# An attention and feed-forward layer on one core: probability buffers, the places of projections, and who splits the weights when

## The chip, the cores and the metric

One core of one Trainium2 chip runs the whole program. The metric is the time of one execution in microseconds (us), the median of three runs. The engines are named as in the profile: PE is TensorE (PEld its weight load), DVE is VectorE, ACT is ScalarE, POOL is GpSimd, SP is SyncE, which only issues DMAs.

## The reference, cut to what matters

Sixteen batch elements, 512 rows of 512 features. First a conditioned transformer layer, then a rotation of each group of four features.

```python
emb = silu(sin_emb(timestep)) @ W_ada + b_ada
scale, shift = split(emb)
x = ln(src) * (1 + scale) + shift                     # (16, 512, 512)
q, k, v = heads(x @ Wq + bq), heads(x @ Wk + bk), heads(x @ Wv + bv)   # 16 heads of 32
scores = einsum(q / sqrt(32), k) + attention_bias     # bias (16, 16, 512, 512), f32, 268 MB
scores = where(src_mask, -inf, scores)
ctx = softmax(scores) @ v
x = x + (ctx @ Wo + bo)
h = ln(x) * g2 + beta2
x = x + gelu2(h @ W1 + b1) @ W2 + b2                  # W1 (512, 2048), gelu2(a) = a*sigmoid(1.702 a)
out = rotate_fours(x, theta, phi)
```

## The kernel before

**Attention.** A batch element is walked in 64 slots: slot 4j+i is head j (0 to 15), query tile i (0 to 3) of 128 rows. All engines run the same list of slots, each in its own program order, and meet at semaphores. Four heads are a group. In slot n

- PE scores tile n+6 (L776; head j+1 or j+2), does the projection matmuls that the table `spread` puts there (L716, L730), and turns the probabilities of key tile n with four transposes (L789) into one of two banks of `ps_probT`. Behind a group's last head PE also multiplies the turned probabilities by v (L759, 16 recorded matmuls for two key tiles) into `ps_ctx`; these stand ahead of the score of their slot.
- DVE copies the odd turned tiles out (L496), then adds the masked bias to the score of tile n+6 and takes its extreme, one fused pass (L917, called the reduce below), then does what `OUT_AT` puts in the slot: the low part of a q or k projection (L943), v (L938), or the modulated x in f32 (L932).
- ACT copies the even turned tiles out (L827), widens the row sums (L836) in slot 2 of a group, takes the exponential of tile n+6 (L853), the rounded x (`x_hi`, L846) and the high part of a projection (L864, placed by `HI_AT`).
- POOL adds the mask to the bias, two tiles at a time (L671), normalises x, and makes `x_lo` as x minus `x_hi` (L640) ahead of the masks 21, 22 (two of them) and 23.
- SP loads the bias (512 KB each) after the reduce that frees its buffer, and stores and stacks the q and k rows.

x for the next batch element is transposed in four parts ("x", 0 to 3) into `ps_fill`, which has two banks that all projections use in turn, in the order of `spread`: k2, q2, v2, v3, k3, q3, x0, x1, x2, x3, k4, q4, v4, k5, q5, v5. The first matmul of each waits until the one two places ahead has been read out. q4 and k4 use the new x: k4 takes one feature part in each of slots 36 to 39 and waits there for its `x_lo`.

**Feed-forward.** Eight passes p over pairs of batch elements. In each, 16 blocks of hidden columns are made in 8 steps s with seven products (Strassen style; L1368, order A11, S2, A12, S3, S1, A22, S4) over four banks of `ps_first`, combined by DVE (U2 L1819, U3 L1828, C22 L1835, C21 L1838, C12 L1842) and put through tanh (ACT L1472) and the gelu product (DVE L1721). S4 waits for C22. ACT rounds g (`split_g`, L1485), POOL makes the low part (L1607), and PE multiplies both by W2 (`onto_out`, L1388, 12 matmuls for each m). In pass 0 alone the weights are split as well: `make_sums` (POOL), `make_w1` (ACT L1494, DVE L1727), `make_w2` (ACT L1499, POOL L1625), stored to DRAM and reloaded in later passes. The second half of a pass runs `onto_out` for m = 0 to 15 and prepares the next pass between them: projections, transposes (L1421), and `split_columns`, in which ACT rounds (L1520) and DVE makes the low part (L1789). Entries 6 to 13 of `split_columns` read sums that DVE makes in `combine` (two threes of L1776, L1778, L1780); entry 6 waits for the first three, entry 7 for the second.

Of the kernel before, what the change touches and what calls it, by code (L numbers as in the profile page):

```python
# [31 lines left out]
P = 128  # L32
# [222 lines left out]
def attention_stage(nc, stage, x, steps, bias, theta, phi, mask, W_ada, b_ada, W_qkv, b_qkv, freqs, Wo, bo, bv, ident, mod,  # L255
# [5 lines left out]
    NT = S // P  # L261
# [42 lines left out]
    prob_last = sb("prob_last", [P, 2, NT // 2, S])  # L304
    probT = sb("probT", [P, GH, NT, S])
# [16 lines left out]
    def bank(name, n=1):  # L322
# [66 lines left out]
              (30, 1, [("x", 0)]), (32, 1, [("x", 1)]), (33, 1, [("x", 2)]), (35, 1, [("x", 3)]),  # L389
# [31 lines left out]
    HI_AT = {("k", 2): 7, ("q", 2): 9, ("k", 3): 25, ("q", 3): 29, ("k", 4): 39, ("q", 4): 43, ("k", 5): 55, ("q", 5): 59}  # L421
    OUT_AT = {("x", 0): 31, ("x", 1): 33, ("x", 2): 34, ("x", 3): 36, ("k", 2): 8, ("q", 2): 11, ("v", 2): 13, ("v", 3): 16, ("k", 3): 27, ("q", 3): 30,
# [53 lines left out]
    def probs(b, j, i):  # L476

        return prob_first[:, (H * b + j) % 3, i, :] if i < NT // 2 else prob_last[:, j % 2, i - NT // 2, :]

    def probs_before(b, j, i):  # L480

        return divmod(H * b + j - (3 if i < NT // 2 else 2), H)
# [54 lines left out]
    with nc.Block() as block:  # L537
# [138 lines left out]
        def _(pe):  # L676
# [57 lines left out]
            def body(mode, b):  # L734
# [11 lines left out]
                for j, i in slots(mode):  # L746
                    g, h = j // GH, j % GH
                    before = group_before(mode, b, g)
                    for kt in ((i - 1, i) if before is not None and h == 0 and i % 2 == 1 else ()):
# [31 lines left out]
                    if mode in WHOLE:  # L781
# [6 lines left out]
                        for tq in range(NT):  # L788
                            mm = pe.transpose(ps_probT[:, k % 2, tq * P:(tq + 1) * P],  # L789
                                              probs(b, j, tq)[:, i * P:(i + 1) * P], ident[:, :])  # L790
# [23 lines left out]
        def _(act):  # L814
            def body(mode, b):
# [6 lines left out]
                for j, i in slots(mode):  # L822
# [10 lines left out]
                    if (h, i) == (0, 2) and before is not None:  # L833
# [4 lines left out]
                            .then_inc(wide_done.sem, 1)  # L838
                    if mode != END:
# [9 lines left out]
                    t = score_tile(mode, b, j, i)  # L849
                    if t is not None:  # L850
                        tb, tj, ti = t
                        maxed.wait(act, tb, NT * tj + ti)
                        e = act.activation(probs(tb, tj, ti), probs(tb, tj, ti), ACT.Exp,  # L853
                                           bias=negmax[:, tj % 2, ti:ti + 1], scale=-1.0,
                                           accum_out=sums[:, (tj // GH) % 2, ti, tj % GH:tj % GH + 1])
                        e.then_inc(exped.sem, 1)
                    if mode != END:
# [12 lines left out]
        def _(dve):  # L870
# [14 lines left out]
            def body(mode, b):  # L885
# [10 lines left out]
                for j, i in slots(mode):  # L896
# [10 lines left out]
                    if t is not None:  # L907
# [9 lines left out]
                        dve.tensor_tensor_reduce(probs(tb, tj, ti), ps_score[:, (TL * tb + n) % NS, :],  # L917
# [73 lines left out]
def ffn_stage(nc, stage, W1, b1, W2, b2, g2, beta2, Wo, ident, rot, half_pow, ctx_dram, normal_dram, mod_dram,  # L991
# [156 lines left out]
    with nc.Block() as block:  # L1148

        @block.sync  # L1150
        def _(sp):
# [108 lines left out]
            def first(p):  # L1260
                ahead = p + 1 < NP
                for s in range(NS):
                    for n in range(NW):
                        r = (NS * p + s) * NW + n
                        load_w1(r + WR)
                        if p == 0 and n in (N_S3, NW - 1):
                            if s + 1 < NS:
                                for k in range(3) if n == N_S3 else range(3, NW):
                                    store_w1((s + 1) * NW + k)
                            else:  # L1270
                                load_w2(NF + (n == NW - 1))
                            m = 2 * s + (n == NW - 1)
                            store_w2(m)
                            load_raw_w2(m + 2)
                        if p > 0 and n in (N_S2, N_S3) and s > 0:
                            load_w2(2 * NF * p + 2 * (s - 1) + (n == N_S3) + VR)
# [13 lines left out]
            def second(p):  # L1290
                ahead = p + 1 < NP
                if p == 0:
                    for m in (NF - 2, NF - 1):
                        load_ctx(1, 1, m - NF + 2)
                        load_w2(m + VR)
# [169 lines left out]
        def _(act):  # L1465
# [78 lines left out]
            for p in range(NP):  # L1544
                ahead = p + 1 < NP
                for s in range(NS):
# [18 lines left out]
                    tanh(p, s, 0, I_C11)  # L1565
                    split_g(p, 0, 2 * s)
                    if p == 0:
                        make_w2(2 * s)
                    tanh(p, s, 1, I_U3)
# [4 lines left out]
                    if p == 0 and s + 1 < NS:  # L1574
# [351 lines left out]
```

## Time and profile before

| | |
|---|---|
| median of 3 runs | 3286.79 us (3285.18 to 3289.43) |
| the profiled execution | 3286.79 us, of which the profile's span is 3285.0 us |
| mean granted PE clock | 0.993 |
| PE busy | 3159.6 us, 96% of the span |
| DVE, POOL, ACT busy | 2141.5, 2015.2, 1859.9 us |
| attention | about 30 to 1655 us |
| feed-forward pass 0, steps | about 1725 to 1858 us |
| passes 0 to 7 to the end | 1858 to 3285 us |

Busy time is the time in which an engine's instructions were under way. In a row of instructions the first two figures are the start from the beginning of the span and the duration, and a bracket behind gives the idle time just before and what ended it. A PE matmul shows an end that is modelled, 0.39 us for 512 columns, while the next may start 0.23 us after it, so that PE loses somewhat more than the bracket shows.

### The profile page before, as it was taken

To read this page: it belongs to the slowest core of one execution; us is meant where nothing else is said; L and a number is where in the kernel's file an instruction comes from. 1 tells how busy PE (TensorE), PEld (TensorE's weight loads), DVE (VectorE), ACT (ScalarE), POOL (GpSimd) and SP (SyncE) were. 2 spreads that over 40 slices of the span, in tenths; PEclk is the share of its full clock that TensorE was granted. 3 is DMA by queue.
4 is the path that set the end of the run, shared out by engine and by line. 5 is a ranking of instruction groups with operands and counts; after the bars stand their busy time and mean duration, and the time that the engine had idled before them with its cause. 6 is when DMAs were issued, how large, how long until landed. Compare 5 with 4: busy or idle time off the path is not lost. (4 is left out here: it accounts for less than half of the span.)

```text
span 3285.0 us, 52375 instructions
## 1 busy us (share of the span) xinstructions
PE 3159.6 (96%) x16592; PEld 2373.3 (72%) x16592; DVE 2141.5 (65%) x4445; ACT 1859.9 (57%) x4041; POOL 2015.2 (61%) x1247
## 2 busy tenths in 40 slices
PE   5999999999999999999969999999999999999998
PEld 4777777777777777767638688787877868687787
DVE  3777778777777777877757654554645555464542
ACT  2777777777777777777725243342434434253443
POOL 3888888888878888878745633435333443434413
PEclk9999999999999999999989999999999999999999
DMA  5999999998999999998857677675767757586665
GB/s 188 263 267 272 261 274 279 263 265 270 261 271 267 268 261 264 275 270 261 259 157 269 211 246 222 188 254 180 256 205 221 243 185 247 181 261 207 200 204 166
DMA packets 440432, 785.15 MB, mean 239 GB/s; under 512 B 57024, under 2 KB 106176, under 8 KB 440160
## 3 DMA queue, kind: packets, MB, share of 16 engines
q1 hardware_dynamic: 440160, 781.82, 79.3%
q8 instruction: 135, 2.21, 0.3%
q14 instruction: 137, 1.12, 0.1%
HBM read 591.76 MB, written 89.19 MB: 207 GB/s over the span
## 5 line engine op out<-in xcount | busy, mean ns | idle before, releaser
L671 POOL TENSOR_TENSOR biasm<-biasm,maskb 128x1024 f32<-128x1024 f32 x512 | 1091.8, 2152 | 241.6 <-DMA biasm<-in_fside_Bx16xSxS_dram 238.4
L1388 PE MATMUL ps_out<-w_ring,g_hi 128*128 128x512 f32 x2048 | 678.7, 398 | 15.9 <-POOL w_ring L1625 7.9
L1368 PE MATMUL ps_first<-h_hi,w_ring 128*128 128x512 f32 x1792 | 553.4, 390 | 7.5 <-issue 7.4
L1607 POOL TENSOR_TENSOR g_lo<-g_now,g_hi 128x512 fp32r<-128x512 f32 x128 | 169.3, 1323 | 618.1 <-ACT g_hi L1485 618.1
L776 PE MATMUL ps_score<-k_rows,q_rows 96*128 96x512 f32 x1024 | 493.1, 482 | 3.7 <-issue 3.3
L1388 PEld LDWEIGHTS ps_out<-w_ring,g_hi 128*128 128x128 f32 x2048 | 385.6, 188 | 110.4 <-issue 30.8
L827 ACT ACTIVATE probT<-ps_probT 128x512 f32<-128x512 f32 x512 | 305.2, 596 | 239.6 <-PE ps_probT L789 162.2
L917 DVE CUSTOM_DVE_ANT_0 prob_first<-ps_score,biasm 128x512 f32<-128x512 f32 x512 | 346.9, 684 | 142.7 <-PE ps_score L776 104.0
L917 DVE CUSTOM_DVE_ANT_0 prob_last<-ps_score,biasm 128x512 f32<-128x512 f32 x512 | 346.5, 686 | 139.1 <-PE ps_score L776 109.6
L789 PE MATMUL ps_probT<-ident,prob_first 128*128 128x128 f32 x2048 | 392.9, 273 | 16.8 <-DVE probT L496 10.4
L1388 PE MATMUL ps_out<-w_ring,g_lo 128*128 128x512 f32 x1024 | 399.7, 390 | 0.0
L1368 PEld LDWEIGHTS ps_first<-h_hi,w_ring 128*128 128x128 f32 x1792 | 337.0, 188 | 78.5 <-issue 8.8
L853 ACT ACTIVATE prob_last<-prob_last,negmax 128x512 f32<-128x512 f32 x512 | 366.2, 717 | 47.3 <-DVE negmax L917 45.5
L853 ACT ACTIVATE prob_first<-prob_first,negmax 128x512 f32<-128x512 f32 x512 | 365.0, 716 | 47.1 <-DVE negmax L917 46.3
L789 PE MATMUL ps_probT<-ident,prob_last 128*128 128x128 f32 x2048 | 390.5, 272 | 0.0
L789 PEld LDWEIGHTS ps_probT<-ident,prob_first 128*128 128x128 f32 x2048 | 280.9, 140 | 143.8 <-DVE probT L496 20.4
L496 DVE COPY probT<-ps_probT 128x512 f32<-128x512 f32 x512 | 346.9, 678 | 41.2 <-PE ps_probT L789 38.1
L1368 PE MATMUL ps_first<-h_lo,w_ring 128*128 128x512 f32 x896 | 349.2, 390 | 0.0
L1472 ACT ACTIVATE tmp<-tmp 128x512 f32<-128x512 f32 x256 | 162.2, 634 | 248.3 <-DVE tmp L1835 150.0
L1607 POOL TENSOR_TENSOR g_lo<-g_later,g_hi 128x512 fp32r<-128x512 f32 x128 | 174.1, 1360 | 179.0 <-ACT g_hi L1485 178.9
L776 PEld LDWEIGHTS ps_score<-k_rows,q_rows 96*128 96x128 f32 x1024 | 194.3, 190 | 111.5 <-DVE negmax L917 93.7
L1485 ACT ACTIVATE g_hi<-g_later 128x512 fp32r<-128x512 f32 x128 | 80.6, 630 | 332.4 <-PE ps_out L1388 288.2
(159 smaller groups left out, 5606.8 us busy)
## 6 DMA issues: line engine op xcount, KB each, us to landing
biasm<-in_fside_Bx16xSxS_dram SPq DMA_DIRECT2D x512, 512.0 KB, 7.2
w_ring<-w_parts SPq DMA_DIRECT2D x240, 512.0 KB, 3.7
w_ring<-w_parts SPq DMA_DIRECT2D x392, 256.0 KB, 3.5
k_rows<-k_hi SPq DMA_DIRECT2D x512, 64.0 KB, 6.0
q_rows<-q_hi SPq DMA_DIRECT2D x512, 64.0 KB, 4.0
xn<-in_x_dram SPq DMA_DIRECT2D x16, 1024.0 KB, 8.0
normal_rows<-xn SPq DMA_DIRECT2D x16, 1024.0 KB, 9.2
k_rows<-k_lo SPq DMA_DIRECT2D x256, 64.0 KB, 5.6
```

The costliest lines, as they stand in the source:

```text
L496: copy(probT[:, j % GH, i, :], ps_probT[:, place["p", NT * j + i] % 2, :]).then_inc(done.sem, 1)
L671: pool.tensor_tensor(tile, tile, maskb[:, 2 * half:2 * half + 2, :], ALU.add).then_inc(masked.sem, 1)
L776: pe.matmul(ps_score[:, (TL * sb_ + n) % NS, :], stacked[0][sg % 2][:, sj % GH, si * P:(si + 1) * P], stacked[1][sg % 2][:, sj % GH, :], s ...
L789: mm = pe.transpose(ps_probT[:, k % 2, tq * P:(tq + 1) * P], probs(b, j, tq)[:, i * P:(i + 1) * P], ident[:, :])
L827: copy_out(act, 0, outT_act, lambda o, ps: act.activation(o, ps, ACT.Copy), mode, b, j, i)
L853: e = act.activation(probs(tb, tj, ti), probs(tb, tj, ti), ACT.Exp, bias=negmax[:, tj % 2, ti:ti + 1], scale=-1.0, accum_out=sums[:, (tj / ...
L917: dve.tensor_tensor_reduce(probs(tb, tj, ti), ps_score[:, (TL * tb + n) % NS, :], biasm[:, bias_place(tb, n // 2)[0], n % 2, :], -1.0, LOW ...
L1368: mm = pe.matmul(ps[:, BANK[n], :], w1r[:, place, w, cols], h[:, n, c, :], start=(c == 0 and k == 0 and not onto), stop=(c == 1 and k == 2 ...
L1388: mm = pe.matmul(ps_out[:, t, :], a[:, k % 2, cols], w2r[:, k % VR, w, :], start=(m == 0 and n == 0), stop=(m == NF - 1 and n == 2))
L1472: act.activation(tmp[:, I_TH[i % 2], :], tmp[:, at, :], ACT.Tanh, scale=SIGMOID_RATE / 2).then_inc(th_done.sem, 1)
L1485: act.activation(GHI[:, k % 2, :], src, ACT.Copy).then_inc(ghi_done.sem, 1)
L1607: pool.tensor_tensor(GLO[:, k % 2, :], src, GHI[:, k % 2, :].bitcast(F32), ALU.subtract).then_inc(glo_done.sem, 1)
```

## The change

Five edits. (1) The two halves of the probability buffer: `prob_first` had three places used in turn through all heads of all batch elements; now the places depend on the head alone, head 15 shares place 1 with head 13 and with head 1 of the next batch element. (2) The v products move from slots 1 and 3 of a group to slots 0 and 2. (3) The x parts move by one slot, and so do some of the places where results are read out; ACT takes the exponential of a slot ahead of `x_hi`. (4) In pass 0, `make_w1(s + 1, range(3, NW))` moves ahead on ACT and DVE, the second `make_w2` of a step moves up on ACT and POOL, and SP stores and loads W2 in the next step. (5) `split_columns` 6 to 13 on ACT move from m = 12 to 15 to m = 11 to 14.

```diff
+    buffer_of = [j % 3 for j in range(H - 1)] + [1]
-              (30, 1, [("x", 0)]), (32, 1, [("x", 1)]), (33, 1, [("x", 2)]), (35, 1, [("x", 3)]),
+              (31, 1, [("x", 0)]), (33, 1, [("x", 1)]), (34, 1, [("x", 2)]), (35, 1, [("x", 3)]),
-    HI_AT = {... ("q", 3): 29 ...}
-    OUT_AT = {("x", 0): 31, ("x", 1): 33, ("x", 2): 34, ("x", 3): 36, ("k", 2): 8, ... ("q", 3): 30,
+    HI_AT = {... ("q", 3): 30 ...}
+    OUT_AT = {("x", 0): 32, ("x", 1): 34, ("x", 2): 35, ("x", 3): 36, ("k", 2): 9, ... ("q", 3): 31,
-        return prob_first[:, (H * b + j) % 3, i, :] if i < NT // 2 else prob_last[:, j % 2, i - NT // 2, :]
+        return prob_first[:, buffer_of[j], i, :] if i < NT // 2 else prob_last[:, j % 2, i - NT // 2, :]
     def probs_before(b, j, i):
-        return divmod(H * b + j - (3 if i < NT // 2 else 2), H)
+        if i >= NT // 2:
+            return (b, j - 2) if j >= 2 else (b - 1, j + H - 2)
+        same = [k for k in range(H) if buffer_of[k] == buffer_of[j]]
+        k = same.index(j)
+        return (b, same[k - 1]) if k > 0 else (b - 1, same[-1])
 # PE, attention
-                    for kt in ((i - 1, i) if before is not None and h == 0 and i % 2 == 1 else ()):
+                    for kt in ((i, i + 1) if before is not None and h == 0 and i % 2 == 0 else ()):
 # ACT, attention: the exponential (maxed.wait ... exped.sem) now stands ahead of the block of ("x", n)
 # SP, pass 0
-                        if p == 0 and n in (N_S3, NW - 1):
-                            if s + 1 < NS:
-                                for k in range(3) if n == N_S3 else range(3, NW):
-                                    store_w1((s + 1) * NW + k)
+                        if p == 0 and n in (N_S3, NW - 1) and s + 1 < NS:
+                            for k in range(3) if n == N_S3 else range(3, NW):
+                                store_w1((s + 1) * NW + k)
+                        if n in (N_S2, N_S3) and s > 0:
+                            m = 2 * (s - 1) + (n == N_S3)
+                            if p == 0:
+                                store_w2(m)
+                                load_raw_w2(m + 2)
+                                load_w2(m - 1 + VR)
                             else:
-                                load_w2(NF + (n == NW - 1))
-                            m = 2 * s + (n == NW - 1)
-                            store_w2(m)
-                            load_raw_w2(m + 2)
-                        if p > 0 and n in (N_S2, N_S3) and s > 0:
-                            load_w2(2 * NF * p + 2 * (s - 1) + (n == N_S3) + VR)
+                                load_w2(2 * NF * p + m + VR)
 # ACT, pass 0
                     tanh(p, s, 0, I_C11)
+                    if p == 0 and s + 1 < NS:
+                        make_w1(s + 1, range(3, NW))
                     split_g(p, 0, 2 * s)
                     if p == 0:
                         make_w2(2 * s)
+                        make_w2(2 * s + 1)
                     tanh(p, s, 1, I_U3)
...
-                    if p == 0 and s + 1 < NS:
-                        make_w1(s + 1, range(3, NW))
                     split_g(p, 0, 2 * s + 1)
-                    if p == 0:
-                        make_w2(2 * s + 1)
 # ACT, second half of a pass
-                    if ahead and m in (12, 13, 14, 15):
-                        split_columns(p + 1, 6 + 2 * (m - 12))
-                        split_columns(p + 1, 7 + 2 * (m - 12))
+                    if ahead and m in (11, 12, 13, 14):
+                        split_columns(p + 1, 6 + 2 * (m - 11))
+                        split_columns(p + 1, 7 + 2 * (m - 11))
 # POOL, pass 0: make_w2(2 * s + 1) moves up behind make_w2(2 * s), ahead of split_g(p, 0, 2 * s + 1)
 # DVE, pass 0
                     gelu(p, s, 0, I_C11)
+                    if p == 0 and s + 1 < NS:
+                        make_w1(s + 1, range(3, NW))
...
                     gelu(p, s, 3, I_C12)
-                    if p == 0 and s + 1 < NS:
-                        make_w1(s + 1, range(3, NW))
```

## Rows read from the trace of the kernel before

**Rows 1.** Busy time by engine, PE clock, DMA share, one attention stretch.
```profile
610.00:710.00 100.00, 98.13 (x630) 72.11 (x629) 78.42 (x194) 76.68 (x182) 84.81 (x44) 1.00 1.00 269
```

**Rows 2.** Who waited: PE in attention, in pass 0, in passes 1 on.
```profile
PE ps_fill L730 <- POOL x_lo L640: 10.1, 10, 1.5
...
PE ps_out L1388 <- POOL w_ring L1625: 7.9, 3, 5.7
...
PE ps_out L1388 <- issue: 5.7, 7, 0.8
```

**Rows 3.** PE over slots 30 to 39 of batch element 6.
```profile
718.63 0.48 PE L776 MATMUL ps_score<-k_rows,q_rows 96*128 96x512 f32 x1
...
719.74 0.48 PE L776 MATMUL ps_score<-k_rows,q_rows 96*128 96x512 f32 x1
...
721.22 0.66 PE L716 MATMUL ps_fill<-ident,xn 128*128 128x128 f32 x4 [0.32 <-DVE q_lo L943]
...
724.10 0.50 PE L776 MATMUL ps_score<-k_rows,q_rows 96*128 96x512 f32 x1
...
735.78 0.50 PE L730 MATMUL ps_fill<-x_hi,wk_hi 128*128 128x512 f32 x1 [1.55 <-POOL x_lo L640]
```

**Rows 4.** DVE: the reduce of slot 33, the x read out at 34.
```profile
724.81 0.69 DVE L917 CUSTOM_DVE_ANT_0 prob_last<-ps_score,biasm 128x512 f32<-128x512 f32 x1 [1.11 <-PE ps_score L776]
...
727.92 0.81 DVE L932 TENSOR_SCALAR xf<-ps_fill,mod 128x512 f32<-128x512 f32 x1 [0.38 <-POOL x_lo L640]
```

**Rows 5.** ACT in slots 34 and 35: copy, widening, exponential, rounded x.
```profile
727.27 0.60 ACT L827 ACTIVATE probT<-ps_probT 128x512 f32<-128x512 f32 x1 [0.50 <-PE ps_ctx L759]
727.76 0.62 ACT L836 ACTIVATE rsum_wide<-sums 128x512 f32<-128x512 f32 x1
728.28 0.71 ACT L853 ACTIVATE prob_first<-prob_first,negmax 128x512 f32<-128x512 f32 x1
...
728.99 0.77 ACT L846 ACTIVATE x_hi<-ps_fill,mod 128x512 fp32r<-128x512 f32 x1
```

**Rows 6.** POOL: the fourth x_lo of the same batch element.
```profile
734.47 1.26 POOL L640 TENSOR_TENSOR x_lo<-mask_raw,x_hi 128x512 fp32r<-128x512 f32 x1
```

**Rows 7.** First matmul of v2 in slot 10; DVE's reduce of slot 9.
```profile
689.71 0.40 PE L730 MATMUL ps_fill<-wv_hi,x_hi 128*128 128x512 f32 x1
```
```profile
688.49 0.69 DVE L917 CUSTOM_DVE_ANT_0 prob_last<-ps_score,biasm 128x512 f32<-128x512 f32 x1
```

**Rows 8.** Slot 57's transposes on PE, same batch element.
```profile
763.05 0.38 PE L789 MATMUL ps_probT<-ident,prob_first 128*128 128x128 f32 x2
```

**Rows 9.** DVE in pass 0: two low parts of W1, POOL idle, then POOL busy.
```profile
1753.90 0.42 DVE L1727 TENSOR_TENSOR w_ring<-g_later,w_ring 128x256 fp32r<-128x256 f32 x1
...
1832.65 2.88 DVE L1727 TENSOR_TENSOR w_ring<-y_b,w_ring 128x256 fp32r<-128x256 f32 x2
```

**Rows 10.** DVE in step 4 of pass 0: the first gelu product and C22.
```profile
1790.81 1.18 DVE L1721 SCALAR_TENSOR_TENSOR g_now<-tmp 128x512 f32<-128x512 f32 x1
1793.06 0.75 DVE L1835 SCALAR_TENSOR_TENSOR tmp<-ps_first,b_col,tmp 128x512 f32<-128x512 f32 x1 [1.07 <-PE ps_first L1368]
```

**Rows 11.** PE in step 7 of pass 0: the longest wait and the matmul behind it.
```profile
1836.80 0.77 PE L1388 MATMUL ps_out<-w_ring,g_hi 128*128 128x512 f32 x1 [5.70 <-POOL w_ring L1625]
1837.36 0.63 PE L1388 MATMUL ps_out<-w_ring,g_lo 128*128 128x512 f32 x1
```

**Rows 12.** DMA issues of the page: size and median us from issue to landing.
```profile
w_ring<-w_parts SPq DMA_DIRECT2D x392, 256.0 KB, 3.5
```

**Rows 13.** Second half of pass 1: DVE, ACT and PE at m = 12, 13.
```profile
2115.79 1.67 DVE L1778 TENSOR_TENSOR tmp<-tmp 128x512 f32<-128x512 f32 x1
```
```profile
2114.42 0.63 ACT L1485 ACTIVATE g_hi<-g_later 128x512 fp32r<-128x512 f32 x1 [2.09 <-PE ps_out L1388]
...
2118.22 0.63 ACT L1520 ACTIVATE h_hi<-tmp 128x512 fp32r<-128x512 f32 x1 [2.39 <-DVE tmp L1780]
```
```profile
2120.82 0.47 PE L1388 MATMUL ps_out<-w_ring,g_hi 128*128 128x512 f32 x1 [0.83 <-issue]
```

More of the change, by code:

```diff
@@ L418, in attention_stage @@
     assert len(order) % 2 == 0 and len(qk_order) == 2 * NG
-    HI_AT = {("k", 2): 7, ("q", 2): 9, ("k", 3): 25, ("q", 3): 29, ("k", 4): 39, ("q", 4): 43, ("k", 5): 55, ("q", 5): 59}
-    OUT_AT = {("x", 0): 31, ("x", 1): 33, ("x", 2): 34, ("x", 3): 36, ("k", 2): 8, ("q", 2): 11, ("v", 2): 13, ("v", 3): 16, ("k", 3): 27, ("q", 3): 30,
+    HI_AT = {("k", 2): 7, ("q", 2): 9, ("k", 3): 25, ("q", 3): 30, ("k", 4): 39, ("q", 4): 43, ("k", 5): 55, ("q", 5): 59}
+    OUT_AT = {("x", 0): 32, ("x", 1): 34, ("x", 2): 35, ("x", 3): 36, ("k", 2): 9, ("q", 2): 11, ("v", 2): 13, ("v", 3): 16, ("k", 3): 27, ("q", 3): 31,
               ("k", 4): 41, ("q", 4): 45, ("v", 4): 48, ("k", 5): 57, ("q", 5): 61, ("v", 5): 65}
@@ L474, in score_tile, with probs @@
         return (b + 1, (n - TL) // NT, n % NT) if mode in AHEAD else None
-    def probs(b, j, i):
-        return prob_first[:, (H * b + j) % 3, i, :] if i < NT // 2 else prob_last[:, j % 2, i - NT // 2, :]
+    def probs(j, i):
+        return prob_first[:, buffer_of[j], i, :] if i < NT // 2 else prob_last[:, j % 2, i - NT // 2, :]
     def probs_before(b, j, i):
-        return divmod(H * b + j - (3 if i < NT // 2 else 2), H)
+        if i >= NT // 2:
[3 more added lines that the diff above has]
+        return (b, same[k - 1]) if k > 0 else (b - 1, same[-1])
     def bias_place(b, u):
@@ L789, in body @@
                             mm = pe.transpose(ps_probT[:, k % 2, tq * P:(tq + 1) * P],
-                                              probs(b, j, tq)[:, i * P:(i + 1) * P], ident[:, :])
+                                              probs(j, tq)[:, i * P:(i + 1) * P], ident[:, :])
                         mm.then_inc(turned.sem, 1)
@@ L838, in body @@
                             .then_inc(wide_done.sem, 1)
+                    t = score_tile(mode, b, j, i)
+                    if t is not None:
+                        tb, tj, ti = t
+                        maxed.wait(act, tb, NT * tj + ti)
+                        e = act.activation(probs(tj, ti), probs(tj, ti), ACT.Exp,
+                                           bias=negmax[:, tj % 2, ti:ti + 1], scale=-1.0,
+                                           accum_out=sums[:, (tj // GH) % 2, ti, tj % GH:tj % GH + 1])
+                        e.then_inc(exped.sem, 1)
                     if mode != END:
@@ L848, in body @@
                                 .then_inc(xh_done.sem, 1)
[L849 to L857, printed above, removed]
                         for f in [f for f in order if HI_AT.get(f) == slot and runs(mode, f)]:
@@ L916, in body @@
                         dve.sem_inc(dve_waited, 1)
-                        dve.tensor_tensor_reduce(probs(tb, tj, ti), ps_score[:, (TL * tb + n) % NS, :],
+                        dve.tensor_tensor_reduce(probs(tj, ti), ps_score[:, (TL * tb + n) % NS, :],
                                                  biasm[:, bias_place(tb, n // 2)[0], n % 2, :],
@@ L1292, in second @@
                 if p == 0:
+                    store_w2(NF - 2)
+                    load_w2(NF - 3 + VR)
+                    store_w2(NF - 1)
                     for m in (NF - 2, NF - 1):
@@ L1681, in _ @@
                         make_w2(2 * s)
+                        make_w2(2 * s + 1)
                     split_g(p, 0, 2 * s + 1)
-                    if p == 0:
-                        make_w2(2 * s + 1)
                 if ahead:
```

## The prediction

> **What bounds the kernel now.** I read the page first: PE is busy for 96% of the span, so a change counts only where it makes or removes a wait of PE. The windows by stage then show PE busy for 98 of every 100 us in attention, with the DMA engines near their limit [rows 1], so bias loads arrive late and POOL's chain is late with them. The waits of PE come next: in attention little, the largest sum being the 10.1 us in which k4's last part waits for `x_lo` [rows 2], and in passes 1 on a wait of 0.8 us once a pass. Last I read the timelines of PE, DVE, ACT and POOL side by side, slot by slot in batch element 6 and step by step in pass 0. There the reader is to see which instruction stands in front of which on an in-order engine. So few waits are left that little can be gained, and each new one costs its full length.
>
> **The edits, in order.**
>
> *k2 read out in slot 9 instead of 8.* v2's first matmul waits for it in slot 10, at 689.71. The reduce of slot 9 starts at 688.49 and frees DVE about 0.62 us later; the read-out takes 0.75 us (L943) and some 0.06 us pass to PE: 689.92 [rows 7]. Wait 0.2 us, 16 batch elements: **+3 us** (0 if hidden by later waits, 5 at most).
>
> *The x parts, ACT's order and the v products.* A slot with an x part lasts 1.11 us (718.63 to 719.74) [rows 3]. The wait of x1 for q_lo (721.22) goes: it cost 0.48 us with the modelled end, as x1 now stands a slot further behind and behind a v product. What is late next: x3, now in slot 35, needs x1's bank, read out in DVE's slot 34. The score of slot 34 stands behind the v product, and the reduce starts 0.72 us after it (724.10 and 724.81). Then 0.61 for the reduce, 0.81 for the read-out [rows 4], 0.06: PE may go 2.20 us after the score of 34 and wants to after 1.11 + 0.32. Wait 0.77.
>
> x2 is worse. In slot 34 ACT now does, in this order, the copy (0.49), the widening (0.52), the exponential (0.71) and only then `x_hi` 2 (0.77) [rows 5]; before, `x_hi` 2 stood in slot 33 ahead of the exponential. The copy can start 0.28 us into slot 35, so `x_hi` 2 is there at 0.28 + 2.49 = 2.77 us, and DVE's read-out at 3.6. k4's first matmul wants that bank at 1.11 + 0.77 + 0.32 = 2.2. Wait 1.4. PE thus reaches slot 39 by 0.77 + 1.46 - 0.48 = 1.75 us later. Queued behind DVE's waiting read-out are its copy of slot 35 and the reduce of 36, which PE wants later than that.
>
> Part of it is already paid: where PE waits for the last `x_lo` anyway, POOL's chain, whose last `x_lo` ends at 735.73 [rows 6], which hangs on the bias DMAs, sets slot 39 and does not move. Where it doesn't, POOL's third `x_lo` starts with the later read-out and ends its chain 0.1 us behind PE, so such a batch element loses 1.9. Of 15 x 1.9 = 28, ten waits of 10.1 us in all [rows 2] take in 12 to 13 (each costs some 0.2 to 0.3 more than its bracket, as the ends are modelled), small hidden ones another 1 or 2: **+14 us**. All hidden it is 0; nothing hidden 28.
>
> *The v products themselves* are the same matmuls. They free ACT of 0.5 us in two slots of each group (the bracket of 727.27 [rows 5]), but PE waits there for nothing, so this gains nothing; ACT's cover is PE's own 2 us. The second now stands closer behind the read-out of v3 in group 1, which costs something only where POOL is late there: +1. Later PE gives the q rows more time to land, whose lateness costs PE some tenths in slots 45 and 46: -3.
>
> *Three buffers become two at head 15 and head 1.* The reduce of slot 54 must now wait for the transposes of slot 55, that of 62 for 63. The first are done 0.28 us into slot 56, 2.10 before slot 57's transposes want their bank (763.05) [rows 8]. In between DVE does the reduces of 54 and 55, the context product (L974, as long) and the copy of 55: 3 x 0.61 + 0.69 + 0.06 = 2.58. Wait 0.5, of which up to 0.6 is given back in slot 61 in those batch elements where DVE was held there by the mask. At 62 the v product ahead of the next score covers it. **+3 us** (0 to 7).
>
> *Pass 0.* Old cost: PE waits for POOL's `w2_lo` three times, 7.9 us [rows 2], and behind the longest of 5.70 it runs at 1.2 GHz for twelve matmuls (0.43 apart instead of 0.23) [rows 11], 2.5 us more: 10.4 in all. New: DVE does four low parts of W1 between the first gelu product and C22. One takes 0.42 us alone but 1.44 while POOL works (2.88 for two) [rows 9]. In step 4 POOL is busy without a gap, so C22 starts not at 1793.06 but at 1792.0 + 4 x 1.44 = 1797.7 and ends 0.75 later [rows 10]. S4 follows S1, whose end let C22 start at 1793.06, by one product of six matmuls (1.36 us): it wants C22 at 1794.2 and gets it at 1798.5, wait 4.3. Behind it are C21, C12 and both later gelu products. In steps 5 and 6 the gap from gelu to S4 is a little wider: 3.2 each. PE is then late enough that `w2_lo` is there, and the three old waits go. In step 0 the same order costs 1.9, in steps 1 to 3 0.2 to 0.6 each. New cost 10.7 + 3 against 10.4: **+3 us** (-10 with no new wait, +13 with the slow clock behind each).
>
> SP in pass 0 now stores a W2 block and loads the next raw one in the following step, behind three stores of W1. Such a load takes some 3.5 us [rows 12], so ACT waits up to 3 us for it in its second `make_w2`, with the tanh of C22, C21 and C12 queued behind, and DVE's gelu products behind those. The cover is the rest of the step on PE, some 5 us from S4 to the next `onto_out`: nothing, and 1 to 2 us a step if that cover is gone. The modulation rows that POOL waits for in step 6 are issued 2 to 3 us earlier.
>
> The Trainium skill (SBUF — State Buffer, SBUF: two separate sides) says that such a DVE operation with two SBUF inputs and a GpSimd one exclude each other for a whole instruction. By this the four would take 4 x (1.3 + 0.4) = 6.8 us instead of 5.8, an estimate, and the pass 3 us more; the trace has 1.44 for one, a little under it.
>
> *split_columns a block earlier.* At m = 12 ACT did `split_g` (2114.42), then entry 6, then waited for entry 7 until DVE's second three was done (2118.22) [rows 13]. That wait now stands ahead of `split_g(12)`. DVE's fifth operation loses its collision with POOL (1.67 becomes 0.69), so the sixth ends at 2115.79 + 0.72 + 0.69 = 2117.2, `g_hi` 12 starts 0.55 later behind entry 7, takes 0.63, and `g_lo` 12 ends near 2119.9. PE started m = 12, of 12 matmuls 0.227 apart, at 2120.82 - 1.0 - 2.72 = 2117.1. It is 2.8 to 2.9 us late there and saves the old 1.0 at m = 13: 1.9 net, and m = 14 has 0.7 us to spare. Seven passes, each with the same old 0.8 [rows 2]: **+13 us** (7 to 20). No cover is left: PE is busy and nothing later waits.
>
> Sum: 3 + 14 + 1 - 3 + 3 + 3 + 13 = +34 on the profiled execution's 3286.79 (the span is 3285.0, and the median of the runs is that same 3286.79): **3321 us**.
>
> **Rivals.** *Attention hides its part.* DMA is near its limit, so a slower PE finds bias and rows earlier, and the waits in slots 39, 45, 46 and 61 shrink by what is added. For it: the DMA share of 1.00 [rows 1]. Against: in five of the fifteen the last `x_lo` is not late at all. Attention +4, total 3307. *The clock falls.* Behind the idle of 5.70 PE ran at 1.2 GHz [rows 11]; behind the 1.55 of [rows 3] it did not. The new idles of 2.9 to 4.3 lie between. If the three of steps 4 to 6 do it, +8; if the seven between passes do too, another 17: 3329 to 3346, say 3340. The Trainium skill (TensorE: Matmul & The Clock Gate, Part 1: The HAM clock gate) says that an idle array falls back to half clock; by that rule, the row of 5.70 agrees. *Faster.* ACT's copies in slots 0 and 2 of a group no longer wait 0.5 us for a v product (727.27 [rows 5]). If ACT, early by that, makes `x_hi` and the copies in time, the attention terms of +18 drop out, and PE's idle of some 2 in 100 us [rows 1], 30 us over the stage, can come back: 3287 + 16 - 30 = 3273. It decides where more than 16 of the 30 return. Against: in slot 34 the copy cannot start before slot 35, whatever ACT did before. *No effect.* The new waits are real but all where something else is later: 3287. Against: PE's brackets at m = 13 come from the very wait that moves forward.
>
> **Chances.** The forecast 0.62, attention hidden 0.14, the clock 0.12, no effect 0.06, faster 0.06. The forecast's own bounds are 3308 to 3334; the range takes in most of the first two rivals: 3301 to 3342. The runs before spread by 0.13%, so 0.2%, some 6.6 us, is about what can be told from no change: faster 0.06, same 0.06, slower 0.88.
>
> **What would show it.** In the profile after: a wait of PE for `xf` at L716 near 0.6 and one at L730 of k4 near 1.2 in nearly every batch element; fewer waits for `x_lo` in excess; L730 of v waiting for `k_lo` 0.1 to 0.2; in pass 0 no wait for L1625, but L1368 waiting for L1835 three times, 3 to 4 us; in each of seven passes L1388 idle for some 2.7 us at m = 12 and not at m = 13. The forecast is wrong if `x_hi` 2 is not late, if DVE's copies run beside POOL undisturbed, or if entry 7 does not block `split_g`.

## The result, and the profile after

The changed kernel takes 3346.45 us (median of four runs, 3343.0 to 3351.04) against 3286.68 before on the same chip: ratio 1.018, 95% interval 1.0164 to 1.0196, slower by 60 us. Its profiled execution took 3342.54 us with a span of 3340.7, so the two profiles differ by 55.7 us. The forecast was +34, the range ended at 3342. The executions of the changed kernel differ with the granted clock of TensorE: two at 0.990 took 3343.0 and 3343.6 us, the one at 0.987 took 3351.0.

PE's waits, by stage (attention, pass 0, passes 1 on; the figures are us in total, times, longest):

```profile
PE ps_fill L735 <- DVE xf L936: 19.1, 15, 1.3
PE ps_fill L721 <- DVE mask_raw L936: 8.8, 15, 0.6
PE ps_probT L794 <- DVE probT L501: 8.3, 15, 0.6
PE ps_probT L803 <- DVE probT L501: 5.5, 14, 0.4
...
PE ps_first L1375 <- DVE tmp L1842: 10.8, 4, 4.1
...
PE ps_first L1375 <- ACT tmp L1561: 2.6, 1, 2.6
...
PE ps_out L1395 <- issue: 19.4, 7, 2.8
```

The waits for `x_lo` and for `w2_lo` of [rows 2] are gone, and no wait that hangs on late transfers is left in attention. What stands there now comes in every batch element, or in 14 of the 15, with nearly the same length: it is made by the program's own order. The busy row of the stretch of [rows 1] says the same, PE down from 98.13 to 97.18 and the DMA engines at a share of 0.95 instead of 1.00:

```profile
610.00:710.00 100.00, 97.18 (x622) 70.81 (x621) 77.19 (x192) 74.66 (x180) 82.70 (x43) 1.00 0.95 265
```

Slot 34 to 36 of a batch element, on ACT, DVE and PE in turn. L859 is `x_hi`, L936 the read-out:

```profile
739.93 0.60 ACT L832 ACTIVATE probT<-ps_probT 128x512 f32<-128x512 f32 x1 [0.99 <-PE ps_probT L794]
740.43 0.62 ACT L841 ACTIVATE rsum_wide<-sums 128x512 f32<-128x512 f32 x1
740.95 0.71 ACT L848 ACTIVATE prob_first<-prob_first,negmax 128x512 f32<-128x512 f32 x1
...
741.65 0.77 ACT L859 ACTIVATE x_hi<-ps_fill,mod 128x512 fp32r<-128x512 f32 x1
```
```profile
742.46 0.81 DVE L936 TENSOR_SCALAR xf<-ps_fill,mod 128x512 f32<-128x512 f32 x1 [1.19 <-ACT x_hi L859]
```
```profile
740.72 0.66 PE L721 MATMUL ps_fill<-ident,xn 128*128 128x128 f32 x4 [0.58 <-DVE mask_raw L936]
...
743.32 0.62 PE L735 MATMUL ps_fill<-x_hi,wk_hi 128*128 128x512 f32 x1 [1.27 <-DVE xf L936]
743.73 0.63 PE L735 MATMUL ps_fill<-x_hi,wk_lo 128*128 128x512 f32 x1
744.16 0.63 PE L735 MATMUL ps_fill<-x_lo,wk_hi 128*128 128x512 f32 x1
```

That is the forecast chain, link by link: copy, widening, exponential, only then `x_hi` 2, the read-out behind it, and k4 behind that. The last three rows show something more: starts 0.41 to 0.43 us apart where 0.23 is usual, and the granted clock from 743.6 to 746.9 is 0.50: PE ran at 1.2 GHz instead of 2.4. This happened behind three of the fifteen waits.

The slots measured from score to score, 15 batch elements summed, and the other stages (us, after minus before):

| place | forecast | profiles |
|---|---|---|
| slot 10, k2 | +3 | +4.4 |
| slots 30 to 38, x parts and ACT's order | +28 | +26.4, and 4.5 of slow clock |
| slots 38 to 45, taken in by the old `x_lo` waits | -14 | -11.3 |
| slots 20 to 30, v3 | +1 | +1.1 |
| slots 45 and 46 | -3 | -9.8 |
| slot 52 | 0 | +7.5 |
| slot 57, less slot 61 | +3 | +11.3 - 6.7 = +4.6 |
| a v product across the border of batch elements; end of attention to the first product | 0 | +1.8 and +1.5 |
| pass 0 | +3 | +8.6: new waits 13.4 and slow clock 5.1, old 7.9 and 2.5, brackets that show too little 0.5 |
| the seven changes of pass | +13 | +12.1, and 4.6 of slow clock |
| sum | +34 | +55.7 (the rows, each rounded, add up to 56.0) |

In pass 0, ACT, DVE and PE in steps 3 and 4. L1506 is `make_w2`, L1732 the low parts of W1, L1842 is C22:

```profile
1814.29 0.63 ACT L1506 ACTIVATE w_ring<-turned_out 128x512 fp32r<-128x512 f32 x1 [3.95 <-DMA turned_out<-in_L_cond_W_dram]
1818.03 0.63 ACT L1506 ACTIVATE w_ring<-turned_out 128x512 fp32r<-128x512 f32 x1 [3.11 <-DMA turned_out<-in_L_cond_W_dram]
```
```profile
1829.05 2.95 DVE L1732 TENSOR_TENSOR w_ring<-y_b,w_ring 128x256 fp32r<-128x256 f32 x2
1831.92 1.48 DVE L1732 TENSOR_TENSOR w_ring<-g_later,w_ring 128x256 fp32r<-128x256 f32 x1
1833.33 1.48 DVE L1732 TENSOR_TENSOR w_ring<-y_b,w_ring 128x256 fp32r<-128x256 f32 x1
1834.73 0.74 DVE L1842 SCALAR_TENSOR_TENSOR tmp<-ps_first,b_col,tmp 128x512 f32<-128x512 f32 x1
```
```profile
1767.06 0.77 PE L1375 MATMUL ps_first<-h_hi,w_ring 128*128 128x512 f32 x2 [1.84 <-DVE tmp L1842]
...
1823.14 0.70 PE L1375 MATMUL ps_first<-h_hi,w_ring 128*128 128x512 f32 x2 [2.56 <-ACT tmp L1561]
1835.61 1.01 PE L1375 MATMUL ps_first<-h_hi,w_ring 128*128 128x512 f32 x2 [4.07 <-DVE tmp L1842]
1854.86 0.70 PE L1375 MATMUL ps_first<-h_hi,w_ring 128*128 128x512 f32 x2 [2.40 <-DVE tmp L1842]
1874.18 0.70 PE L1375 MATMUL ps_first<-h_hi,w_ring 128*128 128x512 f32 x2 [2.50 <-DVE tmp L1842]
```

The four low parts cost 1.48 us each and C22 is 4.07 us late where 4.3 was forecast. Behind the waits of 1.84, 4.07 and 2.40 PE ran at 1.2 GHz for a while (granted clock 0.50): from 1767.06, 1835.61 and 1854.86 it took 5.76 to 5.80 us for 18 matmuls, which take 4.1 at 0.227 apart, 1.7 more each. The wait of 2.56 in step 4, at A12, is new and was not foreseen: ACT stands for 7 us in front of raw W2 blocks, three tanh queue behind, and its copy of A11 comes late.

Between passes, the first matmul of m = 12:

```profile
1962.77 0.77 PE L1395 MATMUL ps_out<-w_ring,g_hi 128*128 128x512 f32 x1 [2.77 <-issue]
1963.33 0.63 PE L1395 MATMUL ps_out<-w_ring,g_lo 128*128 128x512 f32 x1
...
2163.51 0.77 PE L1395 MATMUL ps_out<-w_ring,g_hi 128*128 128x512 f32 x1 [2.77 <-issue]
...
2362.95 0.47 PE L1395 MATMUL ps_out<-w_ring,g_hi 128*128 128x512 f32 x1 [2.77 <-issue]
...
2560.78 0.47 PE L1395 MATMUL ps_out<-w_ring,g_hi 128*128 128x512 f32 x1 [2.77 <-issue]
```

The wait is the forecast 2.8 us, seven times, and that of m = 13 is gone. From the third on a pass is 197.83 us long (2362.95 to 2560.78), 1.73 more than the 196.1 of before. The first two intervals are 200.74 and 199.44: behind these two waits PE ran at 1.2 GHz, which cost 2.9 and 1.6 us more.

### The profile page after: what moved, and what is told of

Its sections match the earlier page's. It is cut to its first block and busy times, and to the rows that moved or that the text cites. A ratio compares the mean times of both kernels' runs of the same rounds, so it can differ in the third digit from the quotient of the medians.

```text
span 3340.7 us, 52375 instructions
## 1 busy us (share of the span) xinstructions
PE 3179.0 (95%) x16592; PEld 2383.4 (71%) x16592; DVE 2134.5 (64%) x4445; ACT 1852.4 (55%) x4041; POOL 2011.5 (60%) x1247
## 3 DMA queue, kind: packets, MB, share of 16 engines
q14 instruction: 138, 1.12, 0.1%
```

## The experiments

Times are medians with the ratio to the kernel before on the same chip, and its 95% interval, in brackets. The kernel before itself took 3282.0 us on the chip of e1 to e4, 3281.6 on that of e5 to e8 and 3287.2 on that of e9 to e12, so an expected time, reckoned from 3286.8, is to be compared by its difference. "Stage" figures are from the profiles, against the first profile of before.

Stage figures of attention need care. Six further profiles have attention as it was before. That of e12 is 3.4 us shorter over the fifteen batch elements than the first profile; those of e1, e2, e6, e7 and e8, on the other two chips, are shorter by 6.0, 4.2, 15.9, 6.0 and 6.1. Slots 38 to 45 differ by +1.7 in e12 and by -4.7 to -8.9 in the five, slots 45 and 46 by -0.9 and by -1.0 to +5.2, slots 60 to 63 by -3.2 and by -0.9 to -4.3. Differences of that size in these slots are no effect of an edit. Slots 10, 30 to 38, 52 and 57 agree in all six within 1.2 us.

**One edit at a time.** Each of the first five kernels is the kernel before with one edit.

`e1_split`, edit (5) alone:

```diff
-                    if ahead and m in (12, 13, 14, 15):
+                    if ahead and m in (11, 12, 13, 14):
```

> The kernel before with edit (5) alone: split_columns 6 to 13 at m = 11 to 14 on ACT. Theory A (what the profile after shows): in each of seven passes PE waits 2.77 us at m = 12 and no longer 0.8 at m = 13, which moves the pass by 1.7 us, 7 x 1.7 = 12; behind some of these waits PE runs at 1.2 GHz for a few matmuls (after showed it behind two of seven, 2.9 and 1.6 us), so 12 to 20 us in all: 3299 to 3307. Rival B (the place matters, not the wait): the two slow stretches come from the first two pass boundaries themselves, then they are there again behind exactly the first and the second wait and nowhere else. Rival C (the waits of 2.77 come from all edits together): fewer or shorter waits, within 4 us of before.

3297.91 us (1.0051, 1.0036 to 1.0066). PE's waits from pass 1 on, as in after:

```profile
PE ps_out L1388 <- issue: 19.4, 7, 2.8
```

The stage is 13.6 us longer, 7 x 1.75 and 1.3 of slow clock behind the first of the seven waits. Theory A; C is out. B expected slow clock behind the first and the second wait; here it came behind the first alone, and in e11, with the same seven waits, behind none.

`e2_pass0`, edit (4) alone.

> The kernel before with edit (4) alone, all of it: make_w1 early on ACT and DVE, the second make_w2 early on ACT and POOL, SP's store and load of W2 in the next step. Theory A: pass 0 hangs on nothing in attention, so the stage from the first product to the end of pass 0 is longer by the 8.6 us that the profile after shows (waits 1.84 in step 0, 2.56 and 4.07 at step 4, 2.40 and 2.50 in steps 5 and 6, against 0.84, 1.37 and 5.70 before), 3295. Rival B: part of the 8.6 is due to the state in which attention leaves the queues; then the stage differs by over 3 us from 8.6.

3289.62 us (1.0023, 1.0008 to 1.0038). Pass 0 is 7.1 us longer, with waits at the same five places as in after, 1.84, 2.25, 2.48, 2.93 and 2.83. So A, with sizes that move by 1.6 us between two executions. The wait for C22 in step 4 is 2.48 here and 4.07 in after: here PE ran at 1.2 GHz behind the wait of 2.25 ahead of it and so came later to the next one.

`e3_vprod`, edit (2) alone:

```diff
-                    for kt in ((i - 1, i) if before is not None and h == 0 and i % 2 == 1 else ()):
+                    for kt in ((i, i + 1) if before is not None and h == 0 and i % 2 == 0 else ()):
```

> The kernel before with edit (2) alone: the v products in slots 0 and 2 of a group instead of 1 and 3. Theory A: the wait of slot 52, where the transposed row sums wait 0.40 us for DVE's copy of slot 51 (0.53 us of slot length, 7.5 us in 15 batch elements), comes from this edit, since the product no longer stands between the scores of 50 and 51 and the copy; so it is there in every batch element. As the lateness of bias and rows takes it in (before lost 2.37 us a batch element to waits for x_lo, in slots 45, 46 and 61), the time moves by 0 to 8: 3287 to 3295, say 3289. Rival B: the wait of slot 52 belongs to the x parts or to the buffers; then it is absent here and the time is that of before within 3 us.

3284.84 us (1.0004, 0.9993 to 1.0016): no difference that can be told. But the wait is there:

```profile
PE ps_probT L798 <- DVE probT L496: 5.4, 14, 0.4
```

Slot 52 is longer by 7.4 us in all. Before, the product of 1.9 us stood between the scores of slots 50 and 51, which were 2.70 us apart; DVE did its statistics (0.69) beside it and had the copy of slot 51 ready in time (batch element 6):

```profile
752.14 1.92 PE L759 MATMUL ps_ctx<-probT,v 128*32 128x512 f32 x16
```
```profile
753.25 0.69 DVE L874 BATCH_NORM_STATS2 stats<-xn 128x6 f32<-128x512 f32 x1
```

With the product ahead of both scores, these are 0.70 us apart, and the statistics delay the reduce and the copy of slot 51 (e3):

```profile
753.58 0.69 DVE L874 BATCH_NORM_STATS2 stats<-xn 128x6 f32<-128x512 f32 x1
...
754.78 0.69 DVE L496 COPY probT<-ps_probT 128x512 f32<-128x512 f32 x1
```
```profile
755.61 0.63 PE L798 MATMUL ps_probT<-ident,rsum_wide 128*128 128x128 f32 x4 [0.40 <-DVE probT L496]
```

Slots 30 to 38 gain 4.7, as the wait for q_lo goes. That late loads take in the rest, as theory A has it, is not shown: slots 38 to 45 are 5.4 us shorter, but 5.9 and 7.1 in e1 and e2, whose attention is unchanged.

`e4_buffers`, edit (1) alone.

> The kernel before with edit (1) alone: head 15 uses buffer 1. Theory A: slot 57 waits 0.55 us for DVE's copy in every batch element (0.78 of slot length), 11.3 us gross; of this the lateness of loads takes in what it can (2.37 us a batch element were lost to it before, nearly nothing after), so 0 to 6 are left: 3287 to 3293. Rival B: the lateness stands by itself and is not reduced, then 3298. Rival C: the wait of slot 57 needs the v products' new places, then it is absent and the time is 3287.

3292.31 us (1.0033, 1.0021 to 1.0046). Slot 57 is longer by 11.3 us in all, so C is out. Slots 60 to 63 are shorter by 6.3, against 1.9 and 1.1 in e1 and e2, so some 5 us are given back there. Yet the median rose by 11, which is what rival B gave and more than theory A's 0 to 6. In the profile slots 45 and 46 are 9.8 us longer, 5.5 to 6.4 more than in e1 and e2. Why the lateness did not take in the wait here is open.

`e5_xparts`, edit (3) alone, k2 included.

> The kernel before with edit (3) alone: the x parts and their places of reading out, the exponential ahead of x_hi, k2 read out in slot 9. Theory A: slots 30 to 38 are 1.8 us longer in every batch element (waits of about 0.59 in slot 35 and 1.27 in slot 36, the 0.32 for q_lo gone) and slot 10 by 0.3, 2.1 us or 31 in 15; the lateness of loads, 2.37 us a batch element before, shrinks by as much, so the total moves by only 0 to 10: 3287 to 3297, say 3291. Rival B: the lateness does not shrink, then 3318. Rival C, the clock: behind the wait of 1.27 us PE falls to 1.2 GHz in some batch elements (3 of 15 in the profile after, 1.4 us each), but in others than elements 6, 9 and 12.

3289.76 us (1.003, 1.0019 to 1.0042). Slots 30 to 38 are longer by 0.83 us a batch element, not by 1.8. The expectation was wrong in its main number, and the rows say where: slot 35 waits in one element only, and the clock fell behind none of the waits in slot 36. But slot 36 itself waits in all fifteen, 15.9 us in total, for the same `x_hi` 2 behind the same copy, widening and exponential:

```profile
739.09 0.50 PE L730 MATMUL ps_fill<-x_hi,wk_hi 128*128 128x512 f32 x1 [1.12 <-DVE xf L931]
```

**Two edits together.** That asked for (2) and (3) without the others, `e9_x_and_v`:

> The kernel before with edits (2) and (3) together but for the place of k2: the v products in slots 0 and 2, the x parts a slot later, the exponential ahead of x_hi. Alone, the v products shortened slots 30 to 38 by 0.26 us a batch element and the x parts lengthened them by 0.83. Theory A (the two are not additive: with the product in slot 34 ACT's copy of that slot comes late, its widening and exponential stand ahead of x_hi 2, and the score of slot 34 comes late for DVE): slots 30 to 38 are 1.8 us longer, with the waits of 0.59 in slot 35 and 1.27 in slot 36 as in the profile after, and slot 52 0.53 longer. Time 3288 to 3300 by what lateness of loads takes in. Rival B (additive): 0.57 longer, no wait in slot 35, and the 1.8 of after needs the buffers or k2. The clock: behind the 1.27 us PE falls to 1.2 GHz in up to 3 of 15 batch elements; if the place decides it, it is elements 6, 9 and 12 again.

3304.5 us (1.0052, 1.0033 to 1.007), 4 us above what was expected. PE's waits in attention:

```profile
PE ps_fill L730 <- DVE xf L931: 19.1, 15, 1.3
PE ps_fill L716 <- DVE mask_raw L931: 8.8, 15, 0.6
PE ps_probT L798 <- DVE probT L496: 5.5, 14, 0.4
```

The same rows as in after. Slots 30 to 38 are longer by 30.7 us in all; the two edits alone gave 12.1 and -4.7, which is 23 less. A part of this is only apparent: both edits take away the same wait for q_lo (5.7 us before), and the sum counts its going twice. What is joint is the wait of slot 35, 8.8 us: it needs both edits, as with edit (3) alone a v product still stands ahead of x3. The wait of slot 36 belongs to edit (3) and grows from 15.9 to 19.1 only. And 1.2 GHz came behind three of the waits, as in after, where it cost 4.5 us.

`e10_exp_back` is the kernel after with ACT's exponential behind `x_hi` again.

> The kernel after with ACT's order alone undone: x_hi stands ahead of the exponential again. Theory A: the wait of slot 36 hangs on x_hi 2, which stands behind copy, widening and exponential in slot 34; without the exponential of 0.71 us ahead of it the wait falls from 1.27 to about 0.56, and PE does not fall to 1.2 GHz behind it; attention gets 10 us shorter, up to 15 with the clock: 3332 to 3336. Rival B: the exponential, now behind x_hi, is what is late for the transposed tiles in slots 37 to 40, or DVE's read-outs move without gain; within 4 us of after, 3342 to 3350.

3333.98 us (1.0147, 1.0128 to 1.0167): theory A. PE's wait in slot 36:

```profile
739.27 0.50 PE L735 MATMUL ps_fill<-x_hi,wk_hi 128*128 128x512 f32 x1 [0.56 <-DVE xf L937]
```

1.27 less the exponential's 0.71 is 0.56. Slots 30 to 38 are 15.4 us shorter than in after, 4.5 of them slow clock, and PE never ran at 1.2 GHz behind these fifteen waits. So the exponential ahead of `x_hi` makes more than half of the wait of slot 36; the 0.56 us left still stand behind the copy and the widening.

**Pass 0 apart.** `e6_w2_only` and `e7_w1_only` each take one half of edit (4).

```diff
 # e6: only these lines move (ACT; POOL and SP alike)
                         make_w2(2 * s)
+                        make_w2(2 * s + 1)
 # e7: only these (ACT and DVE)
+                    if p == 0 and s + 1 < NS:
+                        make_w1(s + 1, range(3, NW))
```

> The kernel before with the W2 part of edit (4) alone: the second make_w2 early on ACT and POOL and SP's W2 stores and loads a step later; make_w1 stays in its old place. Theory A: the wait of 2.56 us at the start of step 4 comes from this part (ACT waits 3.95 and 3.11 us for the raw W2 blocks in step 3, with three tanh queued behind), and the waits of 1.84, 4.07, 2.40 and 2.50 us for C22 come from make_w1; here the first is there and the others are not, w2_lo is in time, and the sum of the waits in pass 0 is 2 to 4 us against 7.9: 3280 to 3284. Rival B: the raw loads are late only because make_w1 on ACT delays them; then there is no such wait and the time is 3277 to 3279.

> The kernel before with the W1 part of edit (4) alone: make_w1 for products 3 to 6 early on ACT and DVE; W2 as before. Theory A: PE waits for C22 in steps 0, 4, 5 and 6, 1.8, 4, 2.4 and 2.5 us; PE is late enough by this that w2_lo costs less than the old 7.9: stage +4 to +8, 3291 to 3295. Rival B: POOL's chain, not DVE's, sets the pace of pass 0, and both waits add up to it only once: within 3 us of before. The wait of 2.56 at the start of step 4 for ACT's copy is absent in either case.

The W2 half: 3292.59 us (1.003, 1.0017 to 1.0042), pass 0 longer by 11.2 us. Both theories were wrong. The W1 half: 3286.54 us (1.001, 0.9995 to 1.0024), pass 0 longer by 5.1, with waits for C22 of 1.84, 2.86 and 3.15 and one of 2.14 for `w2_lo`, and none for ACT's copy: theory A by the profile, while the median alone cannot tell A from B. ACT and PE with the W2 half:

```profile
1773.11 0.63 ACT L1502 ACTIVATE w_ring<-turned_out 128x512 fp32r<-128x512 f32 x1 [10.12 <-DMA turned_out<-in_L_cond_W_dram]
```
```profile
1775.23 0.77 PE L1391 MATMUL ps_out<-w_ring,g_hi 128*128 128x512 f32 x1 [5.98 <-POOL w_ring L1627]
...
1783.08 0.71 PE L1371 MATMUL ps_first<-h_hi,w_ring 128*128 128x512 f32 x2 [2.47 <-ACT tmp L1557]
```

So it is the W2 half that makes ACT wait for raw blocks. The two halves together cost less (7.1) than the W2 half alone. A reason that fits the rows: SP stores W1 in order ahead of the W2 blocks, and in e6 it issues nothing between 1746.7 and 1755.44, when the late low parts are done. No run moves this alone. SP's queue in after shows what else stands ahead, and `e11_ctx_later` moves it (start, duration; L1161 is `load_ctx`, L1216 the raw W2 load):

```profile
1797.55 1.06 SPq L1167 DMA_DIRECT2D y_rows<-normal_rows  x2
1798.66 0.50 SPq L1173 DMA_DIRECT2D mod_now_rows<-mod_rows  x1
1799.20 6.99 SPq L1161 DMA_DIRECT2D ctx<-context_t  x4
1806.24 2.52 SPq L1229 DMA_DIRECT2D w_parts<-w_ring  x1
1808.81 0.43 SPq L1216 DMA_DIRECT2D turned_out<-in_L_cond_W_dram  x1
```
```diff
-                    if s == (0 if p else 2) and ahead:
+                    if p > 0 and s == 0 and ahead:
...
                                 load_w2(m - 1 + VR)
+                                if s == 3 and n == N_S3:
+                                    # the two load_normal, load_rows(1, 0) and four load_ctx
```

> The kernel after with SP's block at the end of step 2 of pass 0 (two loads of normal_rows, one of mod_rows, four of ctx, 8.6 us of SP from 1797.55 to 1806.2) moved behind the W2 issues of product S3 in step 3. Theory A: the wait of 2.56 us at the start of step 4 comes from SP's order: the raw W2 blocks are issued behind that block, ACT waits for them 3.95 and 3.11 us with three tanh behind; now they are issued some 5 us earlier, the waits of ACT shrink below 1 us and PE's 2.56 goes: stage shorter by 2.5 to 4 us, 3342 to 3344. Rival B: the W2 stores themselves wait for w2_lo or for space, so the raw blocks come no earlier and nothing changes; or POOL finds its rows late in step 4 and PE waits for it, then 3347 or more.

3342.19 us (1.0162, 1.0141 to 1.0184). ACT's wait in step 3 is down to one, and PE's at A12 is gone:

```profile
1811.02 0.63 ACT L1512 ACTIVATE w_ring<-turned_out 128x512 fp32r<-128x512 f32 x1 [0.99 <-DMA turned_out<-in_L_cond_W_dram]
```
```profile
1830.77 0.70 PE L1381 MATMUL ps_first<-h_hi,w_ring 128*128 128x512 f32 x2 [2.85 <-DVE tmp L1848]
```

That is theory A. ACT's later waits for raw blocks, 1.77 and 3.17 us in step 4, cost PE nothing. Pass 0 is only 0.4 us longer than before, 8 less than in after, but not all of that is the edit's: e10, whose pass 0 is that of after, is about 6 longer than before, with the wait at A12 (2.63) and yet 0.98 in step 0 and 2.45 for C22 in step 4. The edit's own part is the wait at A12, 2.3 to 2.6 us in after, e2 and e10, and what hangs on it. The time against before leaves 6 us of gain over after, with intervals of 7.

**Before, again.** `e12_before_again` is the kernel before unchanged.

> The kernel before, unchanged, for a second profile beside these. It tells how much of the waits in slots 39, 45, 46 and 61 (2.4 us a batch element together in the first profile) changes from one execution to the next. If they are set by the program, they come back within 0.3 us a batch element and the span within 5 us of 3285; if by the state of the transfers, they differ by more. Pass 0 and the pass boundaries come back as they were: 0.84, 1.37 and 5.70 us, seven times 0.8.

3285.54 us (one run), span 3282.7. Pass 0 came back with waits of 0.83, 1.34 and 5.58, the changes of pass with 5.8 us in seven. The fifteen batch elements took 1482.9 us against 1486.4; slots 38 to 45 +1.7, slots 60 to 63 -3.2. The bounds of the expectation were kept, 0.24 us a batch element and 2.3 us of the span. The five profiles of unchanged attention on other chips differ by more; whether chip or execution makes that is open.

**A faster version.** The rows before pointed to two waits that can be had back. `e8_better` is the kernel before with

```diff
                     if ahead and m in (12, 13, 14, 15):
-                        split_columns(p + 1, 6 + 2 * (m - 12))
-                        split_columns(p + 1, 7 + 2 * (m - 12))
+                        for k in ((6,), (7, 8), (9, 10, 11), (12, 13))[m - 12]:
+                            split_columns(p + 1, k)
 # SP, pass 0: behind the W2 load of product S3 in step 5 instead of at that step's end
+                            if s == NT + 1 and n == N_S3:
+                                load_rows(1, 1)
```

> The kernel before with two edits of my own. First, in each pass split_columns 7 is done behind split_g 13 instead of ahead of it, with 6 alone at m = 12, then 7 and 8, 9 to 11, 12 and 13: if the 0.8 us at m = 13 come from ACT's wait for DVE's second three, they go, 7 x 1.0 = 7 us. Second, in pass 0 SP issues the modulation rows for which POOL waits 4.32 us in step 6 right behind the stage's first W2 load in step 5 instead of at its end: the 5.70 us wait for w2_lo shrinks to about 1.4 as in step 5, and with it the slow clock behind it, 6 to 7 us. Theory: 3273 (3271 to 3277). Rival: three entries at m = 14 or the later low parts of DVE make a new wait at the next pass's first products, or the row load delays the stores of W1: 3280 to 3290.

3270.42 us (0.9959, 0.9943 to 0.9976): faster by 13 us. In pass 0, and in the passes behind:

```profile
PE ps_out L1390 <- POOL w_ring L1627: 3.5, 3, 1.3
```
```profile
PE ps_out L1390 <- DVE y_sum L1760: 1.5, 7, 0.2
PE ps_out L1390 <- ACT g_hi L1487: 0.8, 1, 0.8
```

7.9 us of waits for `w2_lo` became 3.5, and the seven waits of 0.8 are gone [rows 2]; the profile gives 6.4 us to the moved load of the modulation rows and 7.1 to the moved entry of `split_columns`. (The profiled execution was 19 us shorter than that of before; 6 of these are in attention, which is unchanged.) What moved was entry 7 to behind `split_g`, the other way from edit (5).

## Why the prediction was wrong

The direction and most mechanisms held. It failed by 22 us in size (55.7 against 34 in the profiles). The largest term was one put at nothing, the slow clock behind the new waits, 14.2 us; the second was slot 52, also put at nothing, 7.5 us. The other misses are small or cancel.

*The clock.* The forecast gave 1.2 GHz behind the new waits no place in the sum and made it a rival of 0.12. It came behind some of them: 4.5 us in attention, 4.6 between passes and 5.1 in pass 0, 14.2 us that the sum lacked (it had already deducted the 2.5 of before). The rival had the waits too long for it: 1.27 us was enough at times, and [rows 3], where 1.55 passed without it, was one execution's row and no bound. Not the place decides: after had it in batch elements 6, 9 and 12, e9 in 0, 10 and 13, e11 in five others; behind the waits of 2.77 it came in 2, 1, 1 and 0 of seven in after, e1, e10 and e11. What the Trainium skill says (TensorE: Matmul & The Clock Gate, Part 1: The HAM clock gate), that an idle array falls to half clock, agrees with these rows where the fall came; 34 of 45 waits of 1.27 us passed without it.

*The v products.* "PE waits there for nothing, so this gains nothing" looked at ACT alone. The product was the cover of DVE's statistics, ahead of the copy of slot 51, and slot 52 lost 7.5 us, 7.4 with this edit alone (e3). This step of the prediction is plainly false.

*SP's order in pass 0.* "The cover is some 5 us: nothing" was false as well. ACT waited not up to 3 us but 3.95 and 3.11, because SP stood in the seven loads at the end of step 2 as well; 2.56 us of PE, shown by its going in e11. The forecast counted the W1 stores ahead of the raw load and left out this block. The sum of the new waits came out right by luck (13.7 forecast, 13.4 measured): 2.56 of it was not foreseen, while steps 5 and 6 were 1.5 us smaller and steps 1 to 3 at nothing. The 5.1 us of slow clock made the difference between +3 and +8.6 in this stage.

*The lateness of loads.* It took in more than forecast, 11.3 + 9.8 + 6.7 us against some 17 in the sum; the rival in which attention hides its part had that right, but the new waits were larger than what there was to hide. How much of the 28 is the edits' doing is not known closely: e9 and e11, on the chip of e12, repeat the 11.3 of slots 38 to 45 (11.1 and 11.5, against 1.7 the other way in e12), but on the other chips these slots are 5 to 9 us shorter with no edit in attention at all. The forecast read its term of 14 off ten waits of one execution; e1 has six of them, 4.4 us instead of 10.1.

*Edits together.* The ratios of the five edits alone add up to 1.014, some 46 us, against 59 for all; with the intervals the 13 between them are uncertain by about 11. One joint cost is shown, the wait of slot 35, which needs edits (2) and (3) together (e9). The forecast had this wait, at 0.77 where 0.59 was measured.

*Slot 57.* The wait was 0.55 as forecast (0.5), but the slot grew by 0.78, as the bracket shows less than PE loses: 11.3 gross instead of 7.5.

Right by the runs: the wait of slot 36 by `x_hi` 2 behind three of ACT's instructions (28 forecast with slot 35, 26.4 measured; e10 takes the exponential's 0.71 back); k2 (4.4 against 3); 1.48 us for a low part of W1 beside POOL against 1.44; 2.77 at m = 12 against 2.8 to 2.9, in every one of 28 waits. The waits for C22 are right in kind, and in size partly by luck: 4.07 in step 4 against 4.3, but 2.45 to 2.86 in e2, e7, e10 and e11; 1.84 in step 0 against 1.9, but 0.98 and 0.97 in e10 and e11; 2.40 and 2.50 in steps 5 and 6 against 3.2. Steps 1 to 3, forecast at 0.2 to 0.6, showed no wait.

## What to carry to other kernels

An operation that PE does for nobody's sake at that moment may still be the cover of another engine: before it is moved, list what every engine does beside it. In an in-order DMA queue, count all that is issued ahead of the moved load, in the neighbouring steps too. And where waits of one to three microseconds are added to a PE that was never idle, leave room in the sum for stretches at half clock. A term that is to be taken in by waits of the kernel before should rest on more than one of its profiles.

## What was not expected of the hardware

PE's fall to 1.2 GHz behind a short idle moves from place to place between executions: behind 1.27 us it came in 3, 3 and 5 of 15 (after, e9, e11), behind 2.77 us in 4 of 28, behind e5's waits of at most 1.12 us and e10's of 0.56 in none of 15 each. Behind the waits for `w2_lo` of 5.50 to 6.86 us it came in all eight profiles that have one. The slow stretches behind 1.27 and 2.77 us cost 1.3 to 2.9 us each. A slow stretch can also cost nothing more, when PE is only the later for its next wait, as in step 4 of e2. Whether 2.77 us truly brings it less often than 1.27, and what decides it, is open.
